# A four-layer kernel: batchwise statistics spread over attention, token maxima taken from squares, and 8-bit quantizing in items of two rows

**Trace summary.** How to read it: one execution, slowest core, us unless ns; L and a number is a source line. 1 busy time by engine, 2 the same in 40 slices (tenths; PEclk the granted TensorE clock), 3 DMA queues, 4 the chain that set the end, 5 groups by cost and what they waited for, 6 DMA issues and landing times. The chain is left out here.

```text
span 1233.3 us, 18075 instructions
## 1 busy us (share of the span) xinstructions
PE 1088.5 (88%) x5477; PEld 819.2 (66%) x5493; DVE 954.9 (77%) x1771; ACT 714.7 (58%) x1451; POOL 445.7 (36%) x410
## 2 busy tenths in 40 slices
PE   4646777988647999999999999999999999998998
PEld 1235553444325678888888888888888888876886
DVE  5979977999846777777778778778777777767874
ACT  4977895776734666565565656656556555632221
POOL 2642003666564434333343334334333334410000
PEclk9966778999877999999999999999999999998999
DMA  8645794010118462673753665654665483302001
GB/s 294 179 148 194 255 310 122 1 69 35 43 43 251 141 203 64 189 243 90 240 163 98 196 202 141 209 170 134 198 176 153 142 257 103 104 17 87 35 35 51
DMA packets 81892, 178.35 MB, mean 145 GB/s; under 512 B 9997, under 2 KB 33063, under 8 KB 81447
## 3 DMA queue, kind: packets, MB, share of 16 engines
q1 hardware_dynamic: 80071, 171.84, 44.9%
q0 software_dynamic: 1760, 5.77, 1.7%
HBM read 108.35 MB, written 34.62 MB: 116 GB/s over the span
## 5 line engine op out<-in xcount | busy, mean ns | idle before, releaser
L1385 POOL TENSOR_TENSOR l_prob_or_e_rows<-l_prob_or_e_rows,l_rinv 128x512 f32<-128x512 f32 x256 | 269.3, 1052 | 431.8 <-DVE l_rinv L1671 431.8
L1578 ACT ACTIVATE l_pT_or_e_work<-l_psp 128x512 fp32r<-128x512 f32 x256 | 153.3, 599 | 210.4 <-PE l_psp L1455 210.2
L1468 PE MATMUL l_psc<-l_pT_or_e_work,l_kv 128*128 128x512 f32 x768 | 243.4, 425 | 4.2 <-DVE l_pT_or_e_work L1682 4.2
L1678 DVE TENSOR_REDUCE l_nmax<-l_pss 128x1 f32<-128x512 f32 x256 | 175.8, 687 | 54.7 <-PE l_pss L1448 53.4
L1583 ACT ACTIVATE l_prob_or_e_rows<-l_pss,l_nmax 128x512 f32<-128x512 f32 x256 | 175.6, 686 | 70.9 <-DVE l_nmax L1678 70.1
L1682 DVE TENSOR_TENSOR l_pT_or_e_work<-l_psp,l_pT_or_e_work 128x512 fp32r<-128x512 f32 x256 | 176.4, 689 | 48.1 <-ACT l_pT_or_e_work L1578 45.3
L1485 PE MATMUL l_pso<-l_outw,l_cT 128*128 128x512 f32 x744 | 203.1, 395 | 1.0 <-DVE l_acc L1690 1.0
L1448 PE MATMUL l_pss<-l_kst_or_e_vw,l_qst 128*128 128x512 f32 x512 | 163.8, 401 | 3.1 <-ACT l_prob_or_e_rows L1583 3.1
L1485 PEld LDWEIGHTS l_pso<-l_outw,l_cT 128*128 128x128 f32 x744 | 137.9, 188 | 37.8 <-issue 3.1
L1455 PE MATMUL l_psp<-ident,l_prob_or_e_rows 128*128 128x128 f32 x1024 | 155.1, 274 | 0.7 <-POOL l_prob_or_e_rows L1385 0.6
L1455 PEld LDWEIGHTS l_psp<-ident,l_prob_or_e_rows 128*128 128x128 f32 x1024 | 128.2, 141 | 38.4 <-POOL l_prob_or_e_rows L1385 4.0
(11 more groups left out here) (238 smaller groups left out, 1781.8 us busy)
## 6 DMA issues: line engine op xcount, KB each, us to landing
l_kst_or_e_vw<-l_kpair SPq DMA_DIRECT2D x128, 256.0 KB, 4.4
l_outw<-s_b SPq DMA_DIRECT2D x64, 512.0 KB, 6.6
l_aw<-s_a SPq DMA_DIRECT2D x32, 512.0 KB, 3.3
s_b<-w_bparts SPq DMA_DIRECT2D x16, 512.0 KB, 4.3
s_xT<-l_xTnext SPq DMA_DIRECT2D x12, 512.0 KB, 5.1
l_xT_or_e_uw<-s_xT SPq DMA_DIRECT2D x12, 512.0 KB, 5.1
w_outweights<-in_head_weights SPq DMA_DIRECT2D x16, 320.0 KB, 4.7
w_midweights<-in_head_weights SPq DMA_DIRECT2D x16, 288.0 KB, 4.8
```

The lines of the kernel that those rows point to most:

```text
L1385: pool.tensor_tensor(prob[:, j % 4, :], prob[:, j % 4, :], rinv[:, j % 4:j % 4 + 1].broadcast_to([P, S]), ALU.mult).then_inc(normed, 1)
L1468: ins = pe.matmul(ps_c[:, slot, :], kv[:, x, c, :], pT[:, slot, y, c, :], start=(c == 0 and m == 0), stop=(c == TPB - 1 and m == 2))
L1578: act.activation(pT[:, (at // 4) % 2, 0, :, (at % 4) * P:(at % 4 + 1) * P], ps_p[:, at % 2, :].rearrange("p (c n) -> p c n", n=P), ACT.Cop ...
L1678: dve.tensor_reduce(nmax[:, j % 4:j % 4 + 1], ps_s[:, j % 2, :], AX_X, ALU.max, negate=True).then_inc(max_done, 1)
```

**Timings so far.**

| what | us |
|---|---|
| median of 3 runs | 1233.0 |
| the profiled execution's own time | 1235.09 |
| its span | 1233.3 |
| DVE (VectorE) busy | 954.9 (77%) |
| PE (TensorE) busy | 1088.5 (88%) |
| ACT (ScalarE) busy | 714.7 (58%) |
| POOL (GpSimd) busy | 445.7 (36%) |

**Task.**

```python
x = x + xattn0(ctx, ctx, mask, pad, layernorm(x), Wq, bq, Wk, bk)   # softmax(mask(q k^T * scale * layernorm(x)))
x = x + ffn0(layernorm(x), w_gate, w_up, w_down, up_index, down_index)
x = x + xattn1(layernorm(x), ctx, Wq, w_kc_q, w_kc_kv, W_qr, W_kr, Wo)   # 16 heads, latent
x = x + ffn1(layernorm(x), Wr, U, V, attr, Wa)                           # 32 experts, top 2

def _reorder_quantize_x(x, idx):          # ffn0: tokens
    scale = jnp.max(jnp.abs(x)) / GLOBAL_DIV
    xr = (x / scale)[:, idx]
    scale_x = jnp.max(jnp.abs(xr), axis=1, keepdims=True) / 448.0
    return (fp8_e4m3(xr / scale_x), scale_x, scale)

def _qlinear(qx, scale_x, scale, W, idx, out_idx=None):   # ffn0: weights
    w_scale = jnp.max(jnp.abs(W[:, idx]), axis=1, keepdims=True) / 448.0
    return qx * scale_x @ (fp8_e4m3(W[:, idx] / w_scale) * w_scale).T * scale

def _L1_ffn_ref(h, Wr, U, V, attr, Wa):
    ...
    aw = sigmoid(attr @ Wa[0])
    return out * (0.9 + 0.2 * (g @ aw)[..., None])
```

**Modification.**

1. Masked attention: `x` and the context are loaded in smaller transfers; the statistics of batch 0 are made first, and those of the others inside the loop over tiles. Masks are made tile by tile. GpSimd's gathers of weights no longer follow the tiles.
2. The mean of an updated token row is now that of the row before the update plus a constant (a softmax row sums to 1), so no sum is accumulated. ScalarE writes the squares of the centred tokens out in float32, and VectorE takes each tile's maximum of them (`top`); GpSimd takes the root later. The centred copy of the tokens by GpSimd and its two maxima in the quantizing stage are gone; the mean enters as a bias (`tok_bias`). All 16 tiles' squares are now made in the attention stage.
3. Quantizing: an item is two rows (128 x 1024), the down weight is cut in two pieces for each row block in place of three; there are two slots, and round(o) follows shift(o) in place of shift(o+1). ScalarE's scaling is still by row.
4. The gate product of the first token tile is made at the end of the quantizing stage. `g_warm` and `l_warm` load ScalarE's tables early. The wait for the last stores of the gated stage is moved into the latent stage.
5. Experts: the gates' weights `aw` are computed in the latent stage's last units; scores are turned in the middle of the first `hidden`, and the statistics of pair 2 come after `gate(0)`.

```diff
+            def top(n):
+                dve.wait_ge(tok_squares, n + 1)
+                dve.tensor_reduce(tok["top"][:, n:n + 1], square_rows[:, n % 2, :], AX_X, ALU.max).then_inc(tok_maxima, 1)
-            for b in range(B):
-                statistics(b)
+            for n in range(TPB):
+                statistics(n)
+            moments(0)
+            for n in range(TPB, STATS_AHEAD):
+                statistics(n)
             for n in range(NT):
+                if n + STATS_AHEAD < NT:
+                    statistics(n + STATS_AHEAD)
+                    if (n + STATS_AHEAD) % TPB == TPB - 1:
+                        moments((n + STATS_AHEAD) // TPB)
                 tile(n, n % TPB, n // TPB)
+                if n > SQUARE_LAG:
+                    top(n - SQUARE_LAG - 1)
             update(NT - 1, 1)
+            for n in range(NT - SQUARE_LAG - 1, NT):
+                top(n)
+STATS_AHEAD = TPB + 2
+SQUARE_LAG = 2
-SLOTS = 4
+SLOTS = 2
+BANKS = 4
+TOPS = ((0, 2), (2, 8), (8, 14), (14, 2 * FC))
-        v = sb("w_v", [P, SLOTS, D])
-        big = sb("w_big", [P, SLOTS, D], BF16)
-        q = sb("w_q", [P, SLOTS, D], BF16)
+        v = sb("w_v", [P, SLOTS, 2 * D])
+        big = sb("w_big", [P, SLOTS, 2 * D], BF16)
+        q = sb("w_q", [P, SLOTS, 2 * D], BF16)
-        PIECES = ((0, 4), (4, 8), (8, FC))
-        DOWN = N + NT
+        PIECES = ((0, 6), (6, FC))
+        TOKENS = N // 2
+        DOWN = TOKENS + NT // 2
         ALL = DOWN + KC * len(PIECES)
...
-            for n in range(NT):
-                pool.wait_ge(scaled, n + 1)
-                pool.tensor_scalar(raw[:, n, :], x_res[:, n, :], neg_mean[:, n:n + 1], 1.0, ALU.add, ALU.mult).then_inc(centred, 1)
...
+                for i, (src, by, at) in enumerate(sources(o)):
+                    if is_token(o):
+                        act.activation(row_of(big, o, i), src, ACT.Abs, bias=tok_bias[:, 1, at:at + 1], scale=by[:, 1, at:at + 1]).then_inc(sized, 1)
+                        act.activation(row_of(v, o, i), src, ACT.Identity, bias=tok_bias[:, 0, at:at + 1], scale=by[:, 0, at:at + 1]).then_inc(scaled, 1)
...
-            def token_tops(h):
-                tiles = slice(h * NT // 2, (h + 1) * NT // 2)
-                dve.wait_ge(centred, (h + 1) * NT // 2)
-                dve.tensor_reduce(tok_top[:, tiles], raw[:, tiles, :], AX_X, ALU.max, apply_absolute_value=True).then_inc(tok_maxima, 1)
...
                 if o < ALL:
                     shift_item(o)
-                if 0 < o <= ALL:
-                    round_item(o - 1)
+                    round_item(o)
                 heads(o)
...
+                if o >= ALL - 4 and o < ALL - 1:
+                    first_gate(o - (ALL - 4))
...
-            hidden(0, 0, ps_g, gate_out, gate_mm)
+            pe.sem_inc(gate_mm, 1)
             hidden(0, FF, ps_u, up_out, up_mm)
...
+            act.activation(warm[:], out_scale[:], ACT.Silu)
...
-                if q == 0:
-                    gate_logits()
-                if q + 2 < PAIRS:
+                if q and q + 2 < PAIRS:
                     statistics(q + 2)
...
-                    if q == 0:
-                        gate_values()
                     gate(q)
+                if q == 0:
+                    statistics(2)
```

More of the change, by code:

```diff
@@ L119, in stage_masked_attention @@
         ps_bias = ps("a_psbias", [P, 2, S])
-        x_loaded = [sem(f"a_x_loaded{b}") for b in range(B)]
+        first_loaded = [sem(f"a_first_loaded{t}") for t in range(TPB)]
+        x_loaded = [sem(f"a_x_loaded{b}") for b in range(1, B)]
+        ctx_loaded = [sem(f"a_ctx_loaded{b}") for b in range(B)]
         w_loaded = sem("a_w_loaded")
@@ L126, in stage_masked_attention @@
         rstd_done = sem("a_rstd_done")
-        bias_made = sem("a_bias_made")
+        mask_made = sem("a_mask_made")
+        pad_made = sem("a_pad_made")
+        ident_made = sem("a_ident_made")
         bias_mm = sem("a_bias_mm")
@@ L150, in _, with load_first, load_x, load_ctx @@
         def _(sp):
+            x_rows = d["x"].rearrange("(n p) c -> p n c", p=P)
+            def load_first(t):
+                sp.dma_start(x_res[:, t, :], x_rows[:, t, :]).then_inc(first_loaded[t], 16)
+            def load_x(b):
+                sp.dma_start(x_res[:, TPB * b:TPB * (b + 1), :], x_rows[:, TPB * b:TPB * (b + 1), :]).then_inc(x_loaded[b - 1], 16)
+            def load_ctx(b):
+                sp.dma_start(ctxT[:, b * S:(b + 1) * S], d["ctxT"][:, b * S:(b + 1) * S]).then_inc(ctx_loaded[b], 16)
+            for t in range(2):
+                load_first(t)
+            sp.dma_start(mask8[:], d["attn_mask"].rearrange("(t p) l -> p t l", p=P)).then_inc(m_loaded, 16)
+            sp.dma_start(pad8[:], d["pad_mask"].rearrange("(o b) l -> o b l", o=1).broadcast_to([P, B, S])).then_inc(m_loaded, 16)
+            for t in range(2, TPB):
+                load_first(t)
             sp.dma_start(wT[:, 0, :], d["L0_WqT"]).then_inc(w_loaded, 16)
             sp.dma_start(wT[:, 1, :], d["L0_WkT"]).then_inc(w_loaded, 16)
+            load_ctx(0)
             sp.dma_start(bias_qk[:, 0:1], d["L0_xattn_bq"].rearrange("(p o) -> p o", o=1)).then_inc(w_loaded, 16)
             sp.dma_start(bias_qk[:, 1:2], d["L0_xattn_bk"].rearrange("(p o) -> p o", o=1)).then_inc(w_loaded, 16)
-            sp.dma_start(ctxT[:], d["ctxT"]).then_inc(w_loaded, 16)
-            x_rows = d["x"].rearrange("(n p) c -> p n c", p=P)
-            for b in range(B):
[L159 to L163, removed]
+            load_x(1)
+            sp.dma_start(w_in["idx"][:], d["down_idx"]).then_inc(w_in["idx_loaded"], 16)
+            load_ctx(1)
+            for b in range(2, B):
+                load_x(b)
+                load_ctx(b)
             sp.dma_start(w_in["raw_d"][:], d["L0_ffn_w_down"].rearrange("(c p) k -> p c k", p=P)).then_inc(w_in["down_loaded"], 16)
@@ L174, in _, with shifts_of @@
             pool.wait_ge(halves, 1)
-            for b in range(B):
+            def shifts_of(b):
                 tiles = slice(TPB * b, TPB * (b + 1))
@@ L181, in _, with gather @@
                 pool.tensor_tensor(shift[:, tiles], neg_mean[:, tiles], rstd[:, tiles], ALU.mult).then_inc(shifts, 1)
[L183 to L189, removed]
-            pool.wait_ge(w_in["idx_loaded"], 16)
[L191 to L200, removed]
+                pool.tensor_scalar(tok["neg_mean"][:, tiles], neg_mean[:, tiles], 1.0, -1.0 / D, ALU.mult, ALU.add).then_inc(tok_means, 1)
+            def gather(row):
+                w, c = ("L0_ffn_w_gate", "L0_ffn_w_up")[row // FC], row % FC
+                group = next(g for g, (first, last) in enumerate(TOPS) if first <= row < last)
+                pool.indirect_dma_start(w_in["raw"][:, row, :], None, d[w],
+                                        bass.IndirectOffsetOnAxis(ap=w_in["idx"][:, c:c + 1], axis=0)).then_inc(w_in["gathered"][group], 16)
+            shifts_of(0)
+            pool.wait_ge(w_in["idx_loaded"], 16)
+            for row in range(2 * FC):
+                if row == 6:
+                    shifts_of(1)
+                if row == 17:
+                    shifts_of(2)
+                gather(row)
+            shifts_of(3)
         @block.tensor
@@ L204, in queries, with keys @@
             def queries(b):
+                pe.wait_ge(ctx_loaded[b], 16)
                 after(pe, q_ready, b)
                 pe.matmul(ps_q[:], wT[:, 0, :], ctxT[:, b * S:(b + 1) * S], start=True, stop=True).then_inc(q_mm, 1)
+            def keys(b):
+                pe.wait_ge(ctx_loaded[b], 16)
+                after(pe, k_ready, b - 1)
+                pe.matmul(ps_k[:, b % 2, :], wT[:, 1, :], ctxT[:, b * S:(b + 1) * S], start=True, stop=True).then_inc(k_mm, 1)
             def bias(n):
+                pe.wait_ge(mask_made, n % TPB + 1)
+                pe.wait_ge(pad_made, n // TPB + 1)
                 after(pe, max_done, n - 1)
@@ L224, in batch @@
                         queries(b + 1)
+                        keys(b + 1)
                     if n + 1 < NT:
                         bias(n + 1)
-            pe.wait_ge(w_loaded, 80)
+            pe.wait_ge(w_loaded, 64)
             queries(0)
[L230 to L233, removed]
+            keys(0)
+            pe.wait_ge(ident_made, 1)
             bias(0)
@@ L250, in exps, with keep_keys, make_mask, make_pad @@
                                accum_out=rsum[:, t % 2:t % 2 + 1]).then_inc(exp_done, 1)
-            act.wait_ge(w_loaded, 80)
-            keep_queries(0)
-            for b in range(B):
+            def keep_keys(b):
                 act.wait_ge(k_mm, b + 1)
                 act.activation(kT[:, b, :], ps_k[:, b % 2, :], ACT.Identity, bias=bias_qk[:, 1:2]).then_inc(k_ready, 1)
+            def make_mask(t):
+                act.activation(mask_bias[:, t, :], mask8[:, t, :], ACT.Copy, scale=MASKED).then_inc(mask_made, 1)
+            def make_pad(b):
```

(184 more changed lines are left out.)

112 lines of the change are left out of this document (48 added, 64 removed).

**Outcome.** Slower: a run takes 1.9% more time than it did.

The changed kernel takes 1257.4 us (median of 4 runs, 1255.89 to 1259.32) beside 1233.4 us for the kernel before on the same chip: the ratio is 1.0193, with a 95% interval from 1.0175 to 1.0212. It is slower by 24 us.

The account below looks back on a forecast made before the run. Where the change acts, VectorE or its near tie with ScalarE was taken to set the time. The terms +6 - 11 - 2.5 - 2 - 5.5 were summed to -15, so 1218 us, 8 times in 10 between 1209 and 1228.

Parts of the forecast that it names:

- Masked attention ends 6 us later: Masked attention: VectorE starts near 14 us, not 25.74, but gets more work; the end moves from 62.3 to near 69.
- about 55 us of work: Masked attention: VectorE's work after its start, with ten tiles' statistics (0.62 us each) and 16 new maxima (about 0.6 us each).
- Quantizing takes 112 in place of 123.6 us: Quantizing stage: 11 us less, with about 102 us of work left for ScalarE and 95 for VectorE.
- their coupling costs something: Quantizing stage: with two wide slots, ScalarE and VectorE hold each other up somewhat; no separate size given, stage put at 112 us.
- The two token maxima: Quantizing stage: two maxima over the tokens are lost, 2 x 4.4 us.
- The seam to the gated product gives 2.5 us: Start of gated product: VectorE's 6.47 us wait shrinks by about 2.5 us; it still waits for the first up product.
- the one to latent attention 2: Before latent attention: the stores' wait and table loads give about 2 us.
- The experts' first step gives 5.5 us: Experts' first step: gates' work delays the scores' choice and holds TensorE for 4.49 us; about 5.5 us come back.
- The strongest way to the other side: Quantizing loses 0.5 us or more per item, gaining nothing; attention's maxima cost 10 us; about 1237 us (any slowdown: 0.08).
- The lost alternation of shift and round: Quantizing stage: losing it takes back most of the some 3 us that 1024-wide instructions save in fixed cost.
- two dependent: Quantizing stage: two dependent 512-wide instructions pass every 1.2 us; at 1024 wide each pair saves about 0.07 us.

**Why the prediction was wrong.**

The prediction was 1218 us (1209 to 1228); the kernel took 1257.4 us.

**The main cause.** The queries' product of each pair of heads goes through one PSUM bank, `w_psa`, which VectorE must empty before TensorE may begin the next pair's. The wide items put the heads' products closer together, counted in items, and this single bank became a gate in every pair. Before, 16 heads were spread over 43 items, one every 2.7; after, over 20 items, one every 1.25. By the formula in `head_at`, a pair's second head and the next pair's first then stand one item apart, so TensorE comes to the next product 3 items behind the pair's second head, and VectorE empties the bank 4 items behind it, one whole item of two rows too late, at all 7 hand-overs from pair to pair. Before, TensorE came 6 items behind at five hand-overs and 5 at two, and VectorE 6 behind; TensorE waited at exactly those two, 7.1 us in all. After, there were seven waits, 45.8 us in all, and the stage went from 123.6 to 151.1 us while VectorE's work fell from 108.2 to 96.4 us. With a second bank for that product, and nothing else but a bank fewer for the turned items, the waits for it were gone, the stage took 123.3 us and the kernel 1230.7 us. With the bank merely emptied one item earlier the kernel took 1241.6 us. With items of one row and four slots again, and all else as changed, it took 1221.6 us.

**Point by point.** Each forecast is set beside the measured length of the stage.

- *Masked attention ends 6 us later.* It was 5.4 us, in part by luck. The start was misjudged (17.1 us, not 14). The "about 55 us of work" behind it was too much: its own terms, 36.6 us from 25.74 to 62.3, ten statistics and 16 maxima, add up to 52.4, and the loop took 52.6. The two slips cancel. The closing seam became shorter too, 0.55 us before VectorE's next work in place of 2.45.
- *Quantizing takes 112 in place of 123.6 us.* It took 151.1 us. This is the step that failed, by 39 us. The work was counted well: 102 us for ScalarE (100.8 measured) and 95 for VectorE (96.4 measured). What failed is "their coupling costs something": ten microseconds were allowed on top of ScalarE's 102, without a reason for that size, and the places at which the four engines meet were not gone through with the new number of items. TensorE's path through the heads' products had no term at all; it stopped for 45.8 us. The two token maxima were indeed gone, and with items of one row and all else as changed the stage took 116.6 us.
- *The seam to the gated product gives 2.5 us, the one to latent attention 2.* Together 4.5 us; the gated stage became 3.2 us shorter, latent attention 0.3 longer. VectorE had its first gate product at once but waited 3.28 us for the first up product, as said; that product it began 5.1 us into the stage in place of 7.1.
- *The experts' first step gives 5.5 us.* The experts' stage became 5.8 us shorter.
- *The strongest way to the other side: two slots make ScalarE and VectorE take turns, the quantizing stage gains nothing, about 1237 us.* It was the right stage with the wrong mechanism and too small a price: the stage lost 27.5 us. Nor do its own terms give 1237: with attention 10 us longer, the stage as before and the other gains of 10 us they come to 1233. A third slot for the rounded items left the kernel at 1258.1 us; the wait only moved to VectorE's next instruction that depends on the heads. The lost alternation of shift and round costs little, about what was said: round starts 1.26 us behind shift where 1.15 us passes between instructions that do not depend on each other, 0.11 us for each of 27 items, 3 us. In the kernel before, the "two dependent" instructions that pass every 1.2 us did not depend on each other, because round followed the shift of the next item. Two such pairs take 2.4 us and a wide one 1.26 + 1.15 = 2.41, so the wide items saved VectorE nothing there.

**What stays open.** With the gate opened by a second bank, wide items still took 6.7 us more in the stage than items of one row (123.3 against 116.6). In that kernel ScalarE waited 14.5 us for stores out of `b_parts`, the two buffers of the heads' out product, which it did not do at all with items of one row or before the change. These stores were issued late: SyncE's queue issues a head's store behind the load that waits for the same head's queries' product. Over the first 14 heads the median time from VectorE's last write to the issue was 2.0 us before, 9.0 in the changed kernel, 3.1 with the second bank and 1.8 with items of one row. So in the changed kernel the gate also reached ScalarE through the stores, and how much of the 27.5 us came that way is not shown. The change had moved each store behind two more loads, and the products that they wait for, as well; the two loads take 0.95 us of the queue in the rows from 144.28 to 145.23 us. Neither the order of the stores nor the heads' distance was tried by itself, and the clock (0.65 against 0.74) may have its part in the 6.7 us. Nor was it tried what wide items give with more room for heads.

**What to carry to other kernels.**

When items are merged, every distance that is counted in items changes its meaning. Work that is strewn among the items keeps its amount but comes at a higher rate per item, and each hand-over of it (write, copy, empty, write again) must be listed anew by item number for each engine. Here the refill came at +3 and the emptying at +4, and TensorE stopped at every hand-over, whatever the engines' sums said. The fullest of ScalarE and VectorE was busy for 100.8 of 151.1 us: such a gap says that waits and not work set the time, though not which wait. A second buffer at the contested place, or emptying it one step earlier, is a small edit that tells whether it is the one.

**What the runs showed that was not expected.**

A wait in a ring can be moved without gain. A third slot for the rounded items took away VectorE's 21.3 us of waiting before `w_q`, and its wait before `w_bparts` rose from 5.5 to 22.5 us; the time stayed within 1 us.

TensorE's stops also made its next work slower. Eight matmuls of the queries' product took 1.94 us after the stop of 6.91 us and 1.06 us at 131.89 us, behind other work of TensorE. The granted clock of the two stretches was 0.50 and 1.00, its levels of 1.2 and 2.4 GHz (the columns are window, length, busy us of PE, PEld, DVE, ACT, POOL with instruction counts, granted clock, DMA share, GB/s):

```profile
131.89:132.95 1.06, 1.06 (x13) 1.06 (x10) 0.36 (x1) 0.78 (x2) 0.00 (x0) 1.00 1.04 425
141.94:143.88 1.94, 1.94 (x9) 1.94 (x10) 1.94 (x1) 1.94 (x4) 0.00 (x0) 0.50 0.00 0
```

The Trainium skill says in "TensorE: Matmul & The Clock Gate", Part 1, that the throttled clock is the default and that activity releases it; these two stretches agree. But the clock was no cause of the loss by itself: with the second bank the mean granted clock of the stage was as low (0.65 against 0.67) and the stage 27.8 us shorter.
